# Expert tiles in three groups, and the squares of batches 1 to 3 on VectorE, in a one-core attention and expert block

## What was changed

Three tables instead of two fix the tiles: 9 (FIRST_TILES) from the counts of batches 0 and 1, 8 more up to EARLY from batch 2, the rest from batch 3. The first two tiles are turned in step 12 of the last batch, and the gate and up matmuls of tile 0 stand before the last values matmuls. In batches 1 to 3 the squares of the query and key projections go from GpSimd to VectorE. GpSimd's row stores are cut in pieces and set between its other work, and its norms and weight remainders come in another order. The inverse norm takes seven vector operations after the seed instead of nine. The start has another order as well: the turn of h ahead of the folding of the weights, fewer warming matmuls (28 for 32, and 4 for 8 before the first operands), and the first scores wait for the first 128 keys alone.

```diff
+    FIRST_TILES = -(-(TOP * (NT - 2 * TT) * P - E * (P - 1)) // P)
     EARLY = -(-(TOP * (NT - TT) * P - E * (P - 1)) // P)
-    HEAT_START = (4, 16, 8, 4)
+    HEAT_START = (2, 4, 14, 4, 4)
+    TILE_STEP = 12
-    LAST_CENTER, LAST_NORM, LAST_TURN, LAST_LOGIT, LAST_RANK = 0, 1, 2, 3, 5
-    MODS_FIRST = 4
+    LAST_X1, LAST_CENTER, LAST_NORM, LAST_TURN, LAST_LOGIT, LAST_RANK = 1, 2, 3, 4, 5, 7
+    MODS_FIRST = 3
...
 # SyncE
             sp.wait_ge(table_ready, 1)
-            for b in range(B - 1):
+            for b in range(B - 2):
                 sp.wait_ge(x_stored[b], 16 * TOP * TT)
-            for j in range(EARLY):
+            for j in range(FIRST_TILES):
+                load(j)
+            sp.wait_ge(table_ready, 2)
+            sp.wait_ge(x_stored[B - 2], 16 * TOP * TT)
+            for j in range(FIRST_TILES, EARLY):
                 load(j)
...
 # GpSimd, from batch 2's stores on
-            squares(3, 0)
+            store_rows(0, 0, 2)
             norm2(1)
-            squares(3, 1)
             weights(8)
             second_rows(1)
+            store_rows(0, 2, 4)
             unit_qk(3)
             weights(9)
-            gated(3)
-            store_rows(0, (1,))
             residual(2)
-            store_rows(1, range(TOP))
             weights(10)
+            store_rows(0, 4, 5)
+            gated(3)
+            store_rows(0, 5, 8)
             weights(11)
+            store_rows(1, 0, 4)
 
             norm2(2)
+            store_rows(1, 4, 8)
             second_rows(2)
             weights(12)
             weights(13)
-            store_rows(2, range(TOP))
             weights(14)
             weights(15)
             residual(3)
+            store_rows(2, 0, 8)
...
 # VectorE
+            def squares(b, half):
+                t0, t1 = half * TT // 2, (half + 1) * TT // 2
+                dve.wait_ge(*freed("qkv", b, t1 - 1))
+                v.tensor_tensor(sq[:, t0:t1], proj[:, t0:t1, 0:2 * D], proj[:, t0:t1, 0:2 * D],
+                                ALU.mult).then_inc(sq_ready, 1)
...
                 prep_qkv(b + 1, 1)
                 post_x1(b - 1)
+                squares(b + 1, 0)
                 prep_qkv(b + 1, 2)
                 post_center(b - 1)
                 prep_qkv(b + 1, 3)
                 post_norm(b - 1)
+                squares(b + 1, 1)
                 weights(n)
                 prep_rn(b + 1)
...
             weights(n)
             weights(n + 1)
+            tile_counts(False)
+            running_sum()
+            tile_table(0, FIRST_TILES)
+            take_tiles(FIRST_TILES)
             post_logit(B - 2)
+            weights(n + 2)
+            largest(B - 2)
+            weights(n + 3)
             choose(B - 2)
             ranks(B - 2)
             addresses(B - 2)
             row_weights(B - 2)
-            early_table()
-            weights(n + 2)
-            weights(n + 3)
+            tile_counts(False)
+            running_sum()
+            tile_table(FIRST_TILES, EARLY - FIRST_TILES)
+            take_tiles(EARLY - FIRST_TILES)
...
 # TensorE
+                    if b == B - 1 and s == TILE_STEP:
+                        pe.wait_ge(*freed("rank", B - 2))
+                        turn(-3)
+                        turn(-2)
...
             pe.wait_ge(wlo, NW)
             pe.wait_ge(table_ready, 1)
-            pe.wait_ge(*freed(*order[-5]))
+            pe.wait_ge(tanh_ready, 2 * B * STEPS - 1)
+            es[0] = expert(0)
+            up(0, es[0])
             values(B - 1, STEPS - 1)
-            turn(-3)
-            pe.wait_ge(fused_ready, B)
-            turn(-2)
-            post(B - 1, 0)
-            for j in range(SLOTS + 2):
+            turn(-1)
+            for j in range(1, SLOTS + 2):
+                if j == FIRST_TILES:
+                    pe.wait_ge(table_ready, 2)
                 if j == EARLY:
-                    pe.wait_ge(table_ready, 2)
+                    pe.wait_ge(table_ready, 3)
...
+                if j == 1:
+                    post(B - 1, 0)
```

More of the change, by code:

```diff
@@ L190, in adaln_block @@
         cum = sb("cum", [P, 4, E])
-        early = sb("early", [P, E + 1])
+        taken = sb("taken", [P, E + 1])
+        taking = sb("taking", [P, E])
         count = sb("count", [P, E])
@@ L215, in adaln_block @@
         s_gates = sem("s_gates")
-        s_c, s_wm, s_wqkv, s_small, s_bo = sem("s_c"), sem("s_wm"), sem("s_wqkv"), sem("s_small"), sem("s_bo")
+        s_c, s_wm, s_wqk, s_wv, s_small, s_bo = (sem(n) for n in (
+            "s_c", "s_wm", "s_wqk", "s_wv", "s_small", "s_bo"))
         s_x = [sem(f"s_x{b}") for b in range(B)]
@@ L253, in adaln_block @@
         gv_ready = sem("gv_ready")
+        first_keys_ready = sem("first_keys_ready")
         gqe_ready = sem("gqe_ready")
@@ L304, in turn_bank @@
             k0, k1 = turn_parts(m)
-            return (AV[:], R[:])[m % 2][:, k0 * P:k1 * P].rearrange("p (k q) -> p k q", q=P)
+            bank = R[:, (m + 3) * P:(m + 4) * P] if m < -1 else (AV[:], R[:])[m % 2][:, k0 * P:k1 * P]
+            return bank.rearrange("p (k q) -> p k q", q=P)
         def turned_x(m):
@@ L331, in by_scalar @@
         def by_scalar(key):
-            return key[0] in ("q", "gate", "mod", "bias", "weight") or key in (("h", 0), *(("qkv", 0, tt) for tt in range(TT)))
+            return key[0] in ("q", "gate", "mod", "weight") or key in (("h", 0), *(("qkv", 0, tt) for tt in range(TT)))
         def freed(*key):
@@ L619, in second_rows, with store_rows @@
                                    ids[:, :, TT * b:TT * (b + 1)].unsqueeze(3)))
-            def store_rows(b, picks):
+            def store_rows(b, r0, r1):
                 pool.wait_ge(w_ready, b + 1)
                 pool.wait_ge(addr_ready, b + 1)
[L624 to L628, removed]
+                for r in range(r0, r1):
+                    k, tt = r // TT, r % TT
+                    n = TT * b + tt
+                    pool.indirect_dma_start(xrows, bass.IndirectOffsetOnAxis(ap=addr[:, k, n:n + 1], axis=0),
+                                            h2x[:, b % 2, k, tt], None).then_inc(x_stored[b], 16)
             def norm2(b):
                 power(rstd2[:], ve2[:], var2_ready, b + 1).then_inc(rstd2_ready, 1)
-            pool.wait_ge(s_wqkv, 48)
+            norm(0, 0)
+            pool.wait_ge(s_wqk, 32)
             gate_products()
-            norm(0, 0)
+            pool.wait_ge(s_wv, 16)
             value_columns()
@@ L643, in _ @@
             pad_ids((NK + E) * P, 1)
[L644 to L648, removed]
             pool.wait_ge(mod_ready, 1)
@@ L652, in _ @@
                             ALU.mult).then_inc(gab_ready, 1)
+            weights(0)
+            weights(1)
+            unit_qk(1)
             gated(1)
+            weights(2)
+            pool.wait_ge(gab_ready, 1)
+            residual(0)
             norm(2, 0)
             norm(2, 1)
-            pool.wait_ge(gab_ready, 1)
-            residual(0)
-            weights(2)
             weights(3)
-            squares(2, 0)
             norm2(0)
-            squares(2, 1)
             weights(4)
@@ L667, in _ @@
             weights(5)
-            gated(2)
-            norm(3, 0)
-            norm(3, 1)
             residual(1)
             weights(6)
+            norm(3, 0)
+            gated(2)
+            norm(3, 1)
             weights(7)
-            store_rows(0, (0,))
-            squares(3, 0)
+            store_rows(0, 0, 2)
             norm2(1)
-            squares(3, 1)
             weights(8)
             second_rows(1)
+            store_rows(0, 2, 4)
             unit_qk(3)
             weights(9)
+            residual(2)
+            weights(10)
+            store_rows(0, 4, 5)
             gated(3)
-            store_rows(0, (1,))
-            residual(2)
-            store_rows(1, range(TOP))
-            weights(10)
+            store_rows(0, 5, 8)
             weights(11)
+            store_rows(1, 0, 4)
             norm2(2)
+            store_rows(1, 4, 8)
             second_rows(2)
@@ L766, in turn_w, with turned @@
                              ).then_inc(th_ready, 1)
-            copy_mods(0, 2)
+            def turned(m):
+                act.wait_ge(turn_done, max(m + 4, 2))
+                if m >= 0:
+                    a.activation(hidT[:, m % 3], turn_bank(m)[:, 0:FC], ACT.Copy).then_inc(hidT_ready, 1)
+                if m + 3 < SLOTS:
+                    a.activation(x_hi[:, m % 3], turned_x(m), ACT.Copy).then_inc(turned_hi_ready, 1)
+            copy_mods(0, MODS_FIRST)
             act.wait_ge(s_affine, 32)
@@ L810, in _ @@
                         turn_w(b - 1)
[L812 to L820, removed]
+                    if not more and s == TILE_STEP:
+                        turned(-3)
+                        turned(-2)
             for j in range(SLOTS + 1):
@@ L874, in mod_gates @@
                 link(v.scalar_tensor_tensor(size, m, -1.0, m, ALU.mult, ALU.max))
+            def mod_gates(half, sign, size):
```

(137 more changed lines are left out.)

61 lines of the change are left out of this document (21 added, 40 removed).

## What the kernel has to compute

```python
mod = (silu(c) @ wmod)                       # six vectors of 128 for each batch: sa, ca, ga, sb, cb, gb
ga, gb = sign(g) * maximum(abs(g), 0.25)     # for ga and gb
h = layernorm(x) * (1 + ca) + sa
xn = layernorm(h) * gamma + beta
q, k, v = xn @ w_q, xn @ w_k, h @ w_v        # per head; q and k are scaled to length 1
res = 0.5 + 0.5 * tanh((q @ k.T - 0.27) * 15)
gate_q, gate_k = 0.25 + 0.75 * sigmoid(q @ g_q), 0.25 + 0.75 * sigmoid(k @ g_k)
x = x + ga * ((res * gate_q * gate_k) @ v @ w_o + b_o)
h = layernorm(x) * (1 + cb) + sb
top2, which = top_k(h @ Ws + bs, 2)          # two experts for each token
y = sum over the two: softmax(top2) * (silu(h @ Wg[e]) * (h @ Wu[e])) @ Wd[e]
x = x + gb * y
```

## The kernel as it stood

| | before |
|---|---|
| median of three runs | 291.47 us |
| the profiled execution's own time | 291.03 us |
| its span | 289.3 us |
| PE busy | 241.9 us (84%) |
| DVE busy | 186.3 us (64%) |
| ACT busy | 181.8 us (63%) |
| POOL busy | 137.7 us (48%) |
| mean granted TensorE clock | 0.955 of full speed |

### One profiled run, no edit

How to read it: one execution, slowest core, us unless ns; L and a number is a source line. 1 busy time by engine, 2 the same in 40 slices (tenths; PEclk the granted TensorE clock), 3 DMA queues, 4 the chain that set the end, 5 groups by cost and what they waited for, 6 DMA issues and landing times.

```text
span 289.3 us, 6015 instructions
## 1 busy us (share of the span) xinstructions
PE 241.9 (84%) x1654; PEld 140.0 (48%) x1665; DVE 186.3 (64%) x643; ACT 181.8 (63%) x305; POOL 137.7 (48%) x183
## 2 busy tenths in 40 slices
PE   2897998799999879999995995798999999999500
PEld 1453332233334213333331321798899999999400
DVE  6687849787896697966542771677845454545146
ACT  2552889698898957887986994334545454545100
POOL 6304544516343267346875176133777444444500
PEclk9999999799999999997999999799999999999855
DMA  4330346033443345003534211221324322110183
GB/s 121 126 99 19 93 103 168 3 92 101 124 124 86 95 105 146 24 24 94 148 94 105 67 49 40 64 69 55 103 79 117 97 69 68 48 36 29 45 313 122
DMA packets 25687, 25.79 MB, mean 89 GB/s; under 512 B 6152, under 2 KB 18504, under 8 KB 25656
## 3 DMA queue, kind: packets, MB, share of 16 engines
q1 hardware_dynamic: 21704, 19.62, 25.0%
q0 software_dynamic: 2272, 4.72, 5.1%
q10 hardware_dynamic: 1680, 1.07, 1.2%
HBM read 10.75 MB, written 6.78 MB: 61 GB/s over the span
## 4 chain that ended last, share of the span: by engine, by line
PE 40%; DVE 26%; issue 12%; POOL 11%; DMA 6%; ACT 2%; SPq 1%; DVEq 0%; POOLq 0%; ACTq 0%
PE S L1569 8%; POOL xrows L627 6%; PE AV L1556 3%; PE AV L1426 3%; PE S L1537 3%; PE R L1368 3%; PE R L1556 3%; PE S L1538 2%; PE S L1539 2%; PE S L1540 2%; PE S L1542 2%; DMA bet<-in_L_attn_beta 2%; PE S L1541 2%; DVE h2x L1050 2%; PE R L1358 2%
## 5 line engine op out<-in xcount | busy, mean ns | idle before, releaser
L800 ACT ACTIVATE tanh<-S 128x1024 f32<-128x1024 f32 x128 | 121.5, 1043 | 17.6 <-PE S L1413 17.5
L1426 PE MATMUL AV<-tanh,gvz 128*32 128x512 f32 x512 | 71.4, 619 | 4.5 <-POOL wul L552 1.8
L704 POOL DMA_INDIRECT yrows<-proj,qkT x39 | 37.3, 957 | 34.9 <-DVE proj L1332 31.1
L826 ACT ACTIVATE sg<-S 128x344 f32<-128x344 f32 x39 | 17.8, 457 | 43.0 <-PE S L1542 43.0
L1413 PEld LDWEIGHTS S<-QA,KA 32*128 32x128 f32 x256 | 13.9, 184 | 57.9 <-ACT tanh L800 35.2
L1323 DVE SCALAR_TENSOR_TENSOR hid<-sg,qkT,S 128x344 f32<-128x344 f32 x39 | 22.3, 572 | 29.9 <-ACT sg L826 29.5
L627 POOL DMA_INDIRECT xrows<-h2x,addr x32 | 31.5, 984 | 14.0 <-issue 8.8
L1413 PE MATMUL S<-QA,KA 32*128 32x512 f32 x256 | 35.8, 501 | 1.8 <-ACT tanh L800 0.9
L1569 PE MATMUL S<-wd,hidT 128*128 (+1 forms) x234 | 32.6, 275 | 0.0
L1569 PEld LDWEIGHTS S<-wd,hidT 128*128 128x128 f32 (+1 forms) x234 | 29.2, 191 | 0.2 <-issue 0.2
L1426 PEld LDWEIGHTS AV<-tanh,gvz 128*32 128x32 f32 x512 | 11.0, 109 | 19.8 <-issue 9.9
(11 more groups left out here) (232 smaller groups left out, 455.9 us busy)
## 6 DMA issues: line engine op xcount, KB each, us to landing
QA<-qkT SPq DMA_DIRECT2D x60, 64.0 KB, 2.1
KA<-qkT SPq DMA_DIRECT2D x60, 64.0 KB, 2.1
qkT<-xrows SPq DMA_DIRECT2D x39, 66.0 KB, 1.8
wraw<-in_L_ffn_Wg SPq DMA_DIRECT2D x8, 172.0 KB, 3.1
wraw<-in_L_ffn_Wu SPq DMA_DIRECT2D x8, 172.0 KB, 2.3
xin<-in_L_attn_x SPq DMA_DIRECT2D x4, 256.0 KB, 6.0
wd<-in_L_ffn_Wd SPq DMA_DIRECT2D x8, 128.0 KB
room<-yrows SPq DMA_DIRECT2D x4, 256.0 KB, 4.6
```

The costliest lines, as they stand in the source:

```text
L704: pool.indirect_dma_start(yrows, bass.IndirectOffsetOnAxis(ap=xg.bitcast(I32)[:, j % XRING, D:D + 1], axis=0), yv[:, j % YRING], None).the ...
L800: a.activation(tanh[:, n % 4], S[:, n % SPAIRS], ACT.Tanh, bias=-THRESHOLD * SHARPNESS, scale=SHARPNESS).then_inc(tanh_ready, 1)
L1426: last = mm(AV[32 * lane:32 * lane + 32, :], gvz[:, kt, i, lane], tanh[:, n % 4, lane % 2], start=s == 0, stop=s == STEPS - 1)
```

## Timing with the edit

Change in run time: -3.2%.

| | before | after |
|---|---|---|
| median | 292.4 us (4 runs, 290.98 to 295.14) | 283.27 us (4 runs, 282.13 to 284.60) |
| ratio, with 95% interval | | 0.968 (0.958 to 0.977) |
| the profiled execution's own time | 291.03 us | 284.60 us |
| its span | 289.3 us | 282.8 us |
| PE busy | 241.9 us | 245.3 us |

The kernel is 9.1 us faster by the medians, and 6.5 us by the spans of the two profiled executions. The engines do about the same work as before, so the gain is in waits. Medians in this document are over all executions, while the ratios and intervals leave out executions in a slower state, without which two medians change: 277.33 us for the 278.47 us with the ranks later, and 291.22 us for the 291.60 us with GpSimd's old order.

What follows compares the result with a forecast made beforehand. The prediction took ScalarE's tanh to set the pace during attention and TensorE in the tile stage. Gains of 6 + 3 + 2.5 = 11.5 us gave 280 us, between 274 and 286 us, with chance 0.86 of faster.

Steps and rivals of the forecast that it cites:

- three terms: Gains forecast at three places: 6 us between last tanh and tile stage, 3 us inside the batches, 2.5 us at the start.
- The seam between the last tanh and the tile stage: Before the first gate matmul: tile 0 starts 7.9 us sooner; values matmuls and output projection move inside, about 6 us remain.
- The batches: Inside the attention batches: 2.71 us of ScalarE standing still and perhaps 1 us of shorter waits regained, 3 us net.
- the 2.71 us wait: ScalarE idle before 157.34 us: GpSimd's row stores delay batch 2's second norm, for which TensorE waits; all 2.71 us regained.
- The squares: Six squares of 1.06 us leave GpSimd; VectorE's chain to each next batch grows 0.8 us net, much hidden behind tanh.
- The start: Before the first operands: four fewer warming matmuls, two saved operations and a split key copy give some 2.5 us.
- The strongest way to the other side: First table or gather comes after step 12, TensorE stands with tanh waiting behind it; time stays near 288 us.

## Looking back

### Why the prediction held its range with the parts in the wrong sizes

The forecast was 280 us, from 274 to 286 us, and faster. The median is 283.27 us, ratio 0.968 (0.958 to 0.977). Of its three terms one came as stated where it was named, two were mis-sized, and a wait that it did not have took back part of the gain.

The main cause of the measured gain is the order of GpSimd's work in batches 1 and 2. With only that order put back the changed kernel took 291.60 us, 0.995 of the kernel before (0.990 to 1.000), so 8.3 of the 9.1 us went. Other parts gained as well, but the new wait at the ranks, told below, took much of that back. The larger part of the order is one line: batch 2's second norm stood behind eight row stores of batch 1, about 1.27 us of GpSimd each, and TensorE, and with it tanh, waited for what that norm feeds. With four of the stores put behind the norm, and the order otherwise old, the time fell to 286.27 us, and a wait of 5.36 us ahead of tanh became 0.41 us. The same two-line edit in the kernel before, alone, gave 288.33 us, 0.989 of it (0.979 to 0.999). The smaller part, about 3 us, lies in the rest of the order. No run takes it apart, but the traces show where most of it goes: in the old order two short VectorE instructions of batch 1 took 1.30 and 0.89 us beside GpSimd's tensor work, for 0.17 and 0.16 us in the changed kernel, and tanh waited 2.66 us behind them, for 0.77 us. The profiled execution with the old order was also 1.4 us behind by the copy of batch 0's query gates (44.76 against 43.32 us), where TensorE ran at half clock for longer. That is not the order's: the kernel with the old order and four of the stores behind the norm has 43.35 us there, and the kernel with the squares on GpSimd, in the new order, has 44.72 us.

Step by step, as the prediction put it:

- The seam between the last tanh and the tile stage, "about 6 us remain". The mechanism was right: the first gate matmul moved from 183.53 to 174.16 us, 0.2 us behind the last tanh, where it had been 6.9 us behind. The size failed. With the seam alone put back the kernel took 285.40 us, about 2.1 us more by the medians and 3.4 us by the ratios, and the overlapping intervals (0.971 to 0.987 and 0.958 to 0.977) do not resolve it finely. Two things were left out of the sum. With the seam put back, 4.7 us passed between the last tanh and the first gate matmul, not 6.9 us: the row stores of batch 2 began 2.2 us after its ranks in both kernels, but tanh had stood behind the ranks and ended 15.0 us after them, not 12.9 us, so the gathers were issued 0.2 us behind the last tanh, and not 2.0 us behind it. And the tiles of the third table could not come sooner by as much: the changed kernel waits 1.6 us for the gather of tile 17, and the kernel with the old seam does not.
- The batches, "I count 3 us net". The reading of the 2.71 us wait was right, and it is 0.40 us now. The term was too small because it counted that wait and little else: up to step 6 of batch 3 the trace wins 10.5 us, 7.9 us of it behind the first tanh, and the wait is 2.3 us of them. In batch 0 a wait of 2.69 us for the turned queries of batch 1 became 0.26 us, as VectorE made the modulation gates from 33.60 us on and not from 48.92 us; the prediction did not name this move. In batch 1 GpSimd's order won at least 2.1 us (from the copy of its query gates to that of batch 2's, 38.7 us passed with the old order and 36.6 us with the new one). In batch 2 the trace won 1.7 us, with either order; TensorE ran at half clock between 134 and 136 us in the kernel before and nowhere in that batch after the change, which has one more warming matmul there. No run isolates this or the move of the gates.
- The squares. The prediction gave 0.8 us of harm to VectorE's chain and counted their leaving GpSimd as help. With the squares of batches 1 to 3 back on GpSimd the time was 283.17 us, so help and harm together are nothing that can be measured. The Trainium skill, GPSIMD Engine Reference, section Engine selection, has elementwise work with two inputs about twice as slow there as on VectorE. Here a square took 1.08 us on GpSimd and 0.69 us on VectorE, 1.6 times, and the time of the kernel did not depend on the choice.
- The start, "some 2.5 us": the first tanh came 2.66 us sooner. The term held at that place, but batch 0 kept only 1.06 us of it by the copy of its query gates. No run isolates its parts.
- The strongest way to the other side had TensorE standing in batch 3 for a late first table or gather at step 12. TensorE did stand there, but earlier and for the ranks. The new first table, 5.2 us of short VectorE instructions, was put ahead of batch 2's expert choice, and the rank matmuls stayed in step 9, ahead of the next scores: TensorE waited 5.61 us and ScalarE 4.96 us. With the ranks and the row weights moved two steps later the kernel took 278.47 us, 4.8 us less, with 3.80 us of that wait still there. No run moves the table itself. The prediction looked for the cost of the new table at its reader, the gathers, and not at the work behind it on the engine that makes it.

That the time fell inside the range was in part luck, as the errors nearly cancelled. By a rough sum, which mixes traces and medians, the batches gave 10.53 - 2.66 = 7.9 us where 3 were counted, 4.9 us too little; the seam gave 2.1 us where 6 were counted, 3.9 us too much; the ranks cost at least the 4.8 us that were not counted. That leaves the gain 3.8 us short of the forecast 11.5 us; by the medians, 9.1 us, it was 2.4 us short.

### What to carry to other kernels

Look at what an in-order engine does just before the short instruction that others wait for: moving four of eight row stores behind a 1 us norm gave about 4 us by the medians, 0.989 of the time (0.979 to 0.999), in a two-line edit. Work added to an engine off the bottleneck has to be priced at the next thing behind it in its queue that the bottleneck waits for, and that reader can be moved: putting the ranks two steps later took 4.8 us off. A stage that starts sooner gains only as far as its own later inputs come sooner as well: here one gather held TensorE for 1.6 us at tile 17.

### What the runs showed of the hardware

While TensorE stood for 5.61 us ahead of the ranks of batch 2, the granted clock fell to 0.50 of full speed, which is the lower of its two levels, 1.2 GHz, and it was back at 1.00 from 165 us on. A score group took 0.80 us there instead of 0.51 us, and ScalarE idled 1.02 us more. These are windows of the kernel after: stretch, length, busy us (and count) of PE, PEld, DVE, ACT and POOL, then the granted clock, the DMA share and GB/s.

```profile
158.00:160.00 2.00, 1.46 (x11) 0.37 (x11) 1.35 (x11) 0.00 (x0) 0.00 (x0) 0.50 0.33 73
...
165.00:170.00 5.00, 5.00 (x41) 1.44 (x33) 2.31 (x6) 5.00 (x8) 3.78 (x5) 1.00 0.12 41
```

Short VectorE instructions grew long beside GpSimd's tensor work. The kernel after has these on its timeline, in the chain to the late choice:

```profile
155.37 0.91 POOL L562 TENSOR_TENSOR wul<-wraw,wuh 128x344 fp32r<-128x344 f32 x1 [1.03 <-DVE wuh L1181]
155.42 1.01 DVE L1095 TENSOR_TENSOR oh<-iota,topf 128x32 f32<-128x32 f32 x2
156.24 1.31 POOL L608 TENSOR_TENSOR xb<-xin,gab 128x512 f32<-128x512 f32 x1
156.47 1.14 DVE L1098 TENSOR_TENSOR pick<-oh 128x32 bf16<-128x32 f32 x1
```

In the kernel before the same two steps ran while GpSimd was idle.

```profile
162.26 0.29 DVE L1084 TENSOR_TENSOR oh<-iota,topf 128x32 f32<-128x32 f32 x2
162.59 0.19 DVE L1087 TENSOR_TENSOR pick<-oh 128x32 bf16<-128x32 f32 x1
```

That is 0.72 and 0.95 us more, 1.7 us of the chain to the ranks, and each ends with GpSimd's instruction or just after it. The Trainium skill, SBUF — State Buffer, section Who interferes with whom, says that a VectorE instruction with two SBUF inputs and a GpSimd instruction that reads SBUF exclude each other, and the one that starts second waits. The trace agrees. For these two instructions no run takes the overlap away by itself, so for them the cause is argued. For two others a change of GpSimd's order alone does it: a cast of 128x8 in batch 1 took 1.30 us beside GpSimd's product of 1.29 us and 0.17 us with GpSimd idle, and a tensor-scalar of 128x4 took 0.89 us beside a remainder of 0.92 us and 0.16 us without it.
